# A six-stage transformer kernel: one barrier a stage end, tables loaded at stage starts, 71 expert steps

## The diff under test

The stage's end keeps the `Block`'s barrier and drops the one behind the clearing. The numbers of the semaphores being cleared are left out when the next stage takes its own. A tiny activation, on a tile that setup fills with zeros, stands at the start of ScalarE's program in both attention stages (Exp) and in the expert stages (Silu). The expert stages run 71 steps in place of 72, and there is one spare tile less.

```diff
-STEPS = 72
+STEPS = 71
@@ allocate
+    k.clearing = set()
+
     def sem(name):
-        k.used.append(nc.alloc_semaphore(name))
+        num = next(n for n in nc.free_semaphores if n not in k.clearing)
+        k.used.append(nc.alloc_semaphore(name, num=num))
         return k.used[-1]
...
+    k.warm = sb("warm", [1, 8])
@@ setup, block.vector
             nc.vector.memset(k.ones[:, :], 1.0)
+            nc.vector.memset(k.warm[:, :], 0.0)
@@ first_layer and second_layer, block.scalar
+            nc.scalar.activation(k.warm[:, 4:8], k.warm[:, 0:4], ACT.Exp)
@@ experts, block.gpsimd
-                pool.wait_ge(stored[u], 16 * STEPS // 2)
+                pool.wait_ge(stored[u], 16 * ((STEPS + 1 - u) // 2))
@@ experts, block.scalar
+            nc.scalar.activation(k.warm[:, 4:8], k.warm[:, 0:4], ACT.Silu)
@@ finish
     k.nc.clear_and_free_semaphores(k.used)
+    k.clearing = {s.num for s in k.used}
     k.used = []
-    k.nc.all_engine_barrier()
```

## The computation

```python
x = x + attn_a(layernorm(x))   # softmax attention in blocks of 64 positions, 16 heads of 8
x = x + ffn(layernorm(x))      # 8 experts, the best 2 of each token, SiLU-gated, hidden 512
x = x + attn_b(layernorm(x))   # attention over the 16 rows, with a toroidal bias
x = x + ffn(layernorm(x))      # the same expert weights
```

## Where the time went without the edit

| | |
|---|---|
| time, median of 3 (lowest, highest) | 975.71 us (974.56, 979.03) |
| profiled execution, its own time | 975.18 us |
| its span | 973.4 us |
| mean granted TensorE clock | 0.878 of full |
| busy: PE, DVE, ACT, POOL | 708.4, 523.4, 473.5, 396.2 us |
| TensorE busy, second attention stage (470 to 719 us) | 143.8 us |
| chain that ended last | 1% of the span, the final loads and additions |

### Its profile

The page is one execution under the profiler, slowest core; times in us unless marked ns, Lnnn a source line. Parts: engine busy times, 40 slices in busy tenths (PEclk is TensorE's granted clock), DMA queues, the critical chain, the costliest instruction groups (busy, mean ns, idle before and its releaser), DMA issues. The chain is left out here.

```text
span 973.4 us, 26881 instructions
## 1 busy us (share of the span) xinstructions
PE 708.4 (73%) x8764; PEld 583.4 (60%) x8765; DVE 523.4 (54%) x1810; ACT 473.5 (49%) x876; POOL 396.2 (41%) x458
## 2 busy tenths in 40 slices
PE   1688877831699999998077898761109999999940
PEld 1356555521588888887035676661108888888830
DVE  3367888863356555554253565642305555555524
ACT  0689877630355555553058897520005555555510
POOL 1223777786033333333231154588732333333320
PEclk9989999975799999999558999985559999999985
DMA  7001222212111111111330000001211111111107
GB/s 204 8 12 45 68 83 87 76 56 67 32 47 47 49 46 47 47 47 36 99 118 24 26 3 10 31 29 39 69 39 41 49 44 49 47 47 49 45 20 259
DMA packets 54045, 54.51 MB, mean 56 GB/s; under 512 B 8272, under 2 KB 43472, under 8 KB 53968
## 3 DMA queue, kind: packets, MB, share of 16 engines
q1 hardware_dynamic: 42608, 32.19, 12.1%
q0 software_dynamic: 8704, 18.11, 5.8%
q10 hardware_dynamic: 2656, 3.15, 0.9%
HBM read 29.51 MB, written 23.90 MB: 55 GB/s over the span
## 5 line engine op out<-in xcount | busy, mean ns | idle before, releaser
L1581 POOL DMA_INDIRECT expert_out<-moe_a_out,moe_a_place x72 | 69.0, 958 | 153.0 <-DVE moe_a_out L1716 153.0
L1581 POOL DMA_INDIRECT expert_out<-moe_b_out,moe_b_place x72 | 69.0, 958 | 152.7 <-DVE moe_b_out L1716 152.7
L1613 PE MATMUL wide<-wgu,moe_a_hi 128*128 x288 | 96.7, 417 | 0.5 <-issue 0.5
L1613 PE MATMUL wide<-wgu,moe_b_hi 128*128 x288 | 96.7, 417 | 0.4 <-issue 0.4
L1629 PE MATMUL wide<-wd,moe_a_hidT 128*128 x576 | 76.4, 276 | 1.1 <-DVE moe_a_out L1716 0.7
L1629 PE MATMUL wide<-wd,moe_b_hidT 128*128 x576 | 76.4, 276 | 1.0 <-DVE moe_b_out L1716 0.7
L1669 ACT ACTIVATE moe_a_glow<-wide 128x512 f32<-128x512 f32 x72 | 43.0, 598 | 69.9 <-PE wide L1613 69.8
L1669 ACT ACTIVATE moe_b_glow<-wide 128x512 f32<-128x512 f32 x72 | 43.0, 598 | 69.6 <-PE wide L1613 69.5
L441 POOL DMA_INDIRECT routed<-la_norm_x,la_place x64 | 63.6, 994 | 23.0 <-issue 19.3
L1629 PEld LDWEIGHTS wide<-wd,moe_a_hidT 128*128 128x128 f32 x576 | 70.0, 192 | 1.7 <-issue 1.7
L1629 PEld LDWEIGHTS wide<-wd,moe_b_hidT 128*128 128x128 f32 x576 | 70.0, 192 | 1.6 <-issue 1.6
(11 more groups left out here) (257 smaller groups left out, 1693.4 us busy)
## 6 DMA issues: line engine op xcount, KB each, us to landing
moe_a_rows<-routed SPq DMA_DIRECT2D x72, 66.0 KB, 1.9
moe_b_rows<-routed SPq DMA_DIRECT2D x72, 66.0 KB, 1.9
lb_outs<-expert_out SPq DMA_DIRECT2D x8, 512.0 KB
la_stage<-in_wg SPq DMA_DIRECT2D x8, 256.0 KB, 2.6
la_stage<-in_wu SPq DMA_DIRECT2D x8, 256.0 KB, 2.8
wd<-in_wd SPq DMA_DIRECT2D x8, 256.0 KB, 3.7
kept<-stream SPq DMA_DIRECT2D x8, 256.0 KB, 3.6
stream<-kept SPq DMA_DIRECT2D x8, 256.0 KB
```

The costliest lines, as they stand in the source:

```text
L1581: pool.indirect_dma_start(d.expert[:, :], bass.IndirectOffsetOnAxis(ap=place[s % 4][:, 0:1], axis=0), out[u][:, :], None).then_inc(stored[ ...
L1613: last = nc.tensor.matmul(ps[u][:, :], x[u][:, :], w(j, part), start=i == 0, stop=i == 2)
```

## Measured

The kernel now needs 1.5% less time.

The changed kernel took 961.38 us (median of 4 runs, 959.77 to 965.48), the kernel before 975.76 us (4 runs, 974.56 to 979.03). The ratio is 0.9854, with a 95% interval of 0.9822 to 0.9886: 14.2 us less, between 11 and 17. The forecast was 965.5 us, 962.5 to 969.5 us, so the kernel came out faster than its range.

What follows compares the result with a forecast made beforehand. Six stages run strictly in sequence, so shortening any stage or border shortens the whole, the expert step being the largest term. Savings 5.6 + 2.3 + 2.2 = 10.1 us from 975.7 give 965.6; forecast 965.5 us, range 962.5 to 969.5.

Steps and rivals of the forecast that it cites:

- The step's price, 2.80 us, twice: Two expert stages: 199.1 us over 71 intervals is 2.80 us a step, so one step less in each saves 5.6 us.
- The barrier, 2.3 us: Stage borders: SyncE waited 3.0 us at six second barriers; GpSimd still clears before its own work, so 2.3 us saved.
- the larger part of a border stays: Expert stage ends: the border is mostly not the second barrier; GpSimd's drain of 5.94 us stays.
- The tables, 2.2 us: Attention stages: table loads before the first normalisation and first Exp, moved ahead, save 2.2 of 2.56 us.
- The early Silu load: Expert stages: table loads are hidden, as the first Silu still waited 0.60 us for TensorE; loading ahead is worth nothing.
- the clock of the attention stages: Second attention stage, TensorE busy about 144 us: a clock a fourteenth lower costs some 10 us, ending at 976 us.

## Review

### Why the forecast had the direction and the parts, and missed the size

The main cause of the gain is the expert step that each of the two expert stages no longer runs. With 71 steps in place of 72 and nothing else changed, the kernel took 966.7 and 967.8 us in two measurements, 9.4 and 7.6 us less than before, of a gain of 14.2 us (16.3 us when the whole change was measured again). In every trace with 71 steps the time from an expert stage's first to its last scatter is 196.0 to 196.5 us, in every one with 72 it is 198.8 to 199.3 us.

**The step's price, 2.80 us, twice: right.** The forecast divided the time from first to last scatter by 71 intervals. In the two traces of the changed kernel the two stages together are 5.5 and 5.7 us shorter than before, where the forecast had 5.6. With 71 steps alone they are 6.2 us shorter, but that compares with a stage before whose next-to-last interval happened to be 2.22 us; with 72 steps and the barrier dropped it was 2.00 us, with 71 steps alone 1.99 us. A step in the middle of the loop takes 2.83 us.

**The barrier, 2.3 us: mostly right.** Dropping the second barrier alone gave 3.4 us (1.6 to 5.3). In its trace the four later borders shrank by 2.8 us together. The 3.0 us that SyncE had waited at the second barriers were a fair measure of it, and the discount to 2.3 us was not needed. It was right that the larger part of a border stays: GpSimd's drain at the end of an expert stage, before the first barrier, took 5.85 to 5.95 us in every trace.

**The tables, 2.2 us: right.** The early loads alone gave 2.8 us (0.8 to 5.0), 2.3 us by the trace: the first normalisation came 1.3 us earlier and the first Exp 1.0 us. The early Silu load in the expert stages gave nothing there, as forecast: first to last scatter took 199.2 and 199.3 us, before 199.0 and 199.1. The Trainium skill, "ScalarE activation tables: per-element evaluation and per-set limits", section "What a function is on this engine", puts one load at 1283 ns; the rows here agree, at 1.28 us each.

**The step that failed is what the forecast put on the two attention stages: nothing, unless their clock took the gain away.** All three of its terms lie outside those stages. Outside them (the span, less the time from the first normalisation or first Exp to the last scatter of each) the kernel took 557.6 us before and 546.3 and 546.2 us in two executions of the changed kernel, 11.4 us less, where the forecast had 10.1 us. So its three terms were short by about 1.3 us. The measured gains of 14.2 and 16.3 us are another 3 to 5 us larger. By the traces it is the attention stages that vary enough for that: they took 415.7 us together before, and 417.0 and 410.1 us in the two executions of the changed kernel. A term for them needed a width of several us on the side of the gain as well. The range ended only 3.0 us under the forecast.

What moves the attention stages between executions is TensorE's granted clock. In one execution of the changed kernel it fell to 0.50 (1.2 GHz) for about 7 us in the middle of dense matmuls, and the same eight matmuls took 1.87 us in place of 1.09. The first attention stage took 211.8 us in that execution and 208.1 us in the other. The profile before has such a fall too, at 50.3 us, and 212.4 us. The forecast did name the clock of the attention stages as the way to another result, but only as a loss, priced for the second of them.

The Trainium skill, "TensorE: Matmul & The Clock Gate", section "What's actually happening", says that the window by which the clock is set runs freely and does not restart with a kernel. By that rule identical programs would meet it at different points, and the two traces agree with it, as far as two can: after the first rise the clock first fell at 48.0 us in one and at 164.8 us in the other.

**What stays open** is where the 3 to 5 us beyond 11.4 us come from. One part is the profile before: at 975.2 us it is 1.0 to 1.5 us faster than the medians of the same kernel in the later measurements (976.7 and 976.2 us), so differences against it come out small. In the traces with 71 steps the two attention stages together took 411 us on average (five traces), in those with 72 steps 414 us (three). But one of the five runs the very instructions of the kernel before in its first attention stage, and was 2.5 us shorter there all the same, without the early fall. All three measurements of 71 steps gained more (7.6, 7.9 and 9.4 us, with intervals that begin at 4.9, 5.5 and 6.3 us) than their traces show outside the attention stages (4.6 to 5.9 us). Whether the clock falls less often in the changed kernel, or the rest is chance, these runs do not settle. Nor do the parts add up outside the attention stages: one edit at a time, the traces show 4.6 to 5.9, 1.6 and 1.7 us there, 8 to 9 us in all against 11.4 for the whole. The last stage alone, from the last expert scatter to the end, took between 33.8 and 35.7 us in the five traces of single edits, so 2 us of it belong to no edit. That the smaller table or the constants of 71 steps speed up the attention stages by 3 to 4 us was tested and is out: with 71 steps only in the loops the gain was 7.9 us, with 71 throughout 7.6 us on the same chip.

### What to carry to other kernels

- Where a padded loop runs the same work for spare steps, its count is the first thing to bring to its proven bound. Here the whole stage over its count gave 2.80 us a step and the middle of the loop 2.83 us, and both were good enough; the end of the loop alone, with intervals of 1.85 to 2.2 us, would have misled.
- At a stage's border look at each engine's drain and at the wait of each barrier by itself. Here, at the end of an expert stage, a drain of 5.9 us stood beside a second barrier worth about 0.7 us, and only the smaller one was taken away.
- Before a range is drawn, look for stages in which the clock drops and returns. Two profiles of one program, laid side by side stage by stage, tell how much of a difference belongs to no edit.

### What the runs showed of the hardware

- TensorE's clock fell in the middle of dense work in some executions and not in others of the same program. At one point of the changed kernel it cost 3.9 - 0.7 = 3.2 us within 8 us, although TensorE was busy for all of the 4 us shown (48 to 52 us) in both executions. In both it had waited the same 0.98 and 0.79 us in the stretch before.
- GpSimd's drain took 5.85 to 5.95 us at the end of each expert stage in every trace, and 5.28 to 5.29 us at the end of each attention stage. In both kinds of stage GpSimd issues indirect stores. In the expert stage it begins after the wait for the last stores (457.3 us, 2.4 us after the last scatter began). In setup and in the last stage, where GpSimd has no work, the drain took 0.04 us. Which part of GpSimd's work makes it long was not tested.
